# First row tiles prepared by 128-row block, two blocks' V products merged, and V's SiLU placed after the first U group

## The edit

- Loading and normalizing the first tile goes by block: the first two blocks of x are loaded ahead of Wv; mean and variance are formed for each block (`bn_stats`, `bn_aggr`), and each block has its own power on POOL.
- The rounded part and the remainder of x are taken from the transposes in PSUM, not from a copy in SBUF. Only the first tile is still copied for the sums; T1 and T2 read the second tile from PSUM, and T3 is formed by DVE from T2 and the first tile.
- Blocks 0 and 1 of V run their hi·hi and lo·hi matmuls together, then a transpose, then the matmuls on Wv's remainder. One of the five pieces of that remainder is formed by DVE instead of POOL.
- The transposes of the second tile are spread between V's blocks.
- ACT copies P1 of the first K group ahead of rounding T1 and T4. POOL forms the weight sums of the second K group ahead of T4.
- V's SiLU, eight instructions, moves behind `u_silus` of the first U group: four ahead of the copies of the transposed K, four behind them, and all ahead of the snapshot of the second U group.
- The throwaway matmuls go from 20 and 9 to 10, 1 and 6.
- The later layer norms use `bn_aggr` as well, and buffers of mean and scale are doubled.

```diff
-WARM_UP, WARM_UP_X = 20, 9
+WARM_UP = (10, 1, 6)
...
+            def load_x(i, blocks=range(NB)):
+                for b in blocks:
                     sp.dma_start(nat(i)[:, b, :], x[i * TILE + b * P:i * TILE + (b + 1) * P, :])\
                       .then_inc(x_loaded[i % 2][b], 16)
...
-            load_x(0)
-            load_wv(0)
+            load_x(0, range(0, 2))
+            load_half_wv(0, 0)
+            load_half_wv(0, 1)
+            load_x(0, range(2, NB))
+            load_x(1, range(0, 2))
             load_bv()
-            load_x(1)
+            load_x(1, range(2, NB))
...
-            def power(n):
-                pool.wait_ge(ln_veps, n + 1)
-                pool.tensor_tensor(rstd[:, :], veps[:, :], half[:, :], ALU.pow).then_inc(ln_rstd, 1)
+            def power(n, blocks=slice(0, NB)):
+
+                pool.wait_ge(ln_veps, NB * n + blocks.stop)
+                pool.tensor_tensor(rstd[:, n % 2, blocks], veps[:, n % 2, blocks], half[:, blocks], ALU.pow)\
+                    .then_inc(ln_rstd, blocks.stop - blocks.start)
...
-                    pool.wait_ge(w_split, parts(ring(gamma - 1), 4))
+                    pool.wait_ge(w_split, splits(ring(gamma - 1), 3))
...
                 b21, b12, b22 = (two(ra, o) for o in (1, 2, 3))
-                pool.wait_ge(x_copied, 2 * NB * (p + 1))
-                pool.tensor_tensor(two(rb, T3), b22, b12, ALU.subtract).then_inc(t_sum_pool, 1)
-                pool.wait_ge(t_sum_dve, 2 * p + 2)
+                if p == 1:
+                    pool.wait_ge(x_copied, copied(3, NB - 1))
+                    pool.tensor_tensor(two(rb, T3), b22, b12, ALU.subtract).then_inc(t_sum_pool, 1)
+                pool.wait_ge(t_sum_dve, (2, 5)[p])
                 pool.tensor_tensor(two(rb, T4), b21, two(rb, T2), ALU.subtract).then_inc(t_sum_pool, 1)
...
-            power(0)
-            wv_los(0)
-            power(1)
+            power(0, slice(0, 1))
+            power(0, slice(1, 2))
+            wv_los(0, (0, 2))
+            power(0, slice(2, 3))
+            wv_los(0, (3, 4))
+            power(0, slice(3, 4))
+            power(1, slice(0, 2))
+            power(1, slice(2, 4))
             weight_sums(group(0, K0))
             weight_los(group(0, K0), range(0, 3))
 
             for p in range(2):
                 if p == 0:
+                    weight_sums(group(0, K0 + 1))
                     token_sums(0)
                 else:
                     weight_sums(group(1, K0))
                     weight_los(group(1, K0), range(0, 3))
                 weight_los(group(p, K0), range(3, 4))
                 for j in range(1, GATE0 + 2):
-                    weights(group(p, j))
+                    if p == 0 and j == 1:
+                        weight_los(group(0, K0 + 1))
...
             def x_copy(i, b):
                 tokens = slice(b * P, (b + 1) * P)
+                if i == 0:
+                    act.wait_ge(x_split, b + 1)
                 act.wait_ge(tr_ready, NB * i + b + 1)
                 act.activation(half_of(ra, i % 2)[:, :, tokens],
...
-            def x_parts(i):
-                for b in range(NB):
-                    tokens = slice(b * P, (b + 1) * P)
-                    x_copy(i, b)
-                    act.wait_ge(x_copied, NB * i + b + 1)
-                    act.activation(xb_hi[i][:, :, tokens], half_of(ra, i)[:, :, tokens], ACT.Copy).then_inc(x_hi, 1)
...
+            def x_his(i, b):
+                tokens = slice(b * P, (b + 1) * P)
+                act.wait_ge(tr_ready, NB * i + b + 1)
+                act.activation(xb_hi[i][:, :, tokens], bank[b][:, :].rearrange("p (k n) -> p k n", k=NK), ACT.Copy)\
+                   .then_inc(x_hi, 1)
...
-            def t_his(p):
+            def t_his(p, ops=(T2, T3, T1, T4)):
                 if p == 1:
                     act.wait_ge(prod_done, prods(up(0, NCP - 1), 6))
-                for op in (T2, T3, T1, T4):
+                for op in ops:
                     if op == T2:
-                        act.wait_ge(t_sum_dve, 2 * p + 2)
-                    if op in (T3, T4):
-                        act.wait_ge(t_sum_pool, 2 * p + (1 if op == T3 else 2))
+                        act.wait_ge(t_sum_dve, (2, 5)[p])
+                    if op == T3 and p == 0:
+                        act.wait_ge(t_sum_dve, 3)
+                    if op == T3 and p == 1:
+                        act.wait_ge(t_sum_pool, 2)
+                    if op == T4:
+                        act.wait_ge(t_sum_pool, (1, 3)[p])
                     act.activation(two(xt_hi, op), two(rb, op), ACT.Copy).then_inc(t_hi, 1)
...
-            wv_his(0)
-            x_parts(0)
-            x_normals(1)
+            x_his(0, 0)
+            x_his(0, 1)
+            wv_his(0, range(0, 5))
+            x_copy(0, 0)
+            x_copy(0, 1)
+            x_his(0, 2)
+            x_his(0, 3)
+            x_copy(0, 2)
+            x_normals(1, range(0, 2))
+            x_copy(0, 3)
+            x_his(1, 0)
+            x_normals(1, range(2, NB))
+            x_his(1, 1)
             weight_his(group(0, K0), range(0, 3))
-            v_silus(0, range(0, 2))
-            x_parts(1)
-            v_silus(0, range(2, NB))
-            t_his(0)
-            v_silus(1, range(0, 3))
-
-            def snapshot(gamma):
-
-                act.wait_ge(prod_done, prods(gamma, 1))
-                if gamma >= 1:
-                    act.wait_ge(u2_done, gamma)
-                act.activation(p1[:, :], bank[BA][:, :], ACT.Copy).then_inc(p1_done, 1)
+            x_his(1, 2)
+            x_his(1, 3)
+            t_his(0, (T2, T3))
+            snapshot(group(0, K0))
+            t_his(0, (T1, T4))
+            weight_his(group(0, K0), range(3, 4))
+            weight_his(group(0, K0 + 1))
 
...
-                else:
-                    weight_his(group(0, K0), range(3, 4))
-                    snapshot(group(0, K0))
-                    v_silus(1, range(3, NB))
-                    weight_his(group(0, K0 + 1))
                 k_elus(p, 0, lambda: snapshot(group(p, K0 + 1)))
                 weight_his(group(p, U0))
                 k_elus(p, 1, lambda: snapshot(group(p, U0)))
                 weight_his(group(p, U0 + 1))
                 u_silus(p, 0)
+                if p == 0:
+                    v_silus(0, range(0, NB))
                 k_nats(2 * p)
+                if p == 0:
+                    v_silus(1, range(0, NB))
                 snapshot(group(p, U0 + 1))
                 weight_his(gate(p, 0))
                 u_silus(p, 1)
...
-            def ln_stats_of(n, source, arrived):
+            def ln_block(n, b, source):
+
+                dve.bn_stats(stats[:, n % 2, b, :], source).then_inc(ln_stats, 1)
+
+            def ln_moments_of(n, b):
+
+                dve.wait_ge(ln_stats, NB * n + b + 1)
+                dve.bn_aggr(moments[:, n % 2, b, :], stats[:, n % 2, b, :]).then_inc(ln_moments, 1)
+
+            def ln_veps_of(n, blocks):
+                dve.wait_ge(ln_moments, NB * n + blocks.stop)
+                dve.tensor_scalar(veps[:, n % 2, blocks], moments[:, n % 2, blocks, 1], EPS, None, ALU.add)\
+                   .then_inc(ln_veps, blocks.stop - blocks.start)
...
             def x_los(i, blocks):
                 for b in blocks:
                     dve.wait_ge(x_hi, NB * i + b + 1)
                     tokens = slice(b * P, (b + 1) * P)
-                    dve.tensor_tensor(xb_lo[i][:, :, tokens], half_of(ra, i)[:, :, tokens], f32(xb_hi[i][:, :, tokens]),
-                                      ALU.subtract).then_inc(x_split, 1)
+                    dve.tensor_tensor(xb_lo[i][:, :, tokens], bank[b][:, :].rearrange("p (k n) -> p k n", k=NK),
+                                      f32(xb_hi[i][:, :, tokens]), ALU.subtract).then_inc(x_split, 1)
...
+            def token_sums_at_start():
+
+                t1, t2 = (tokens_of(two(rb, op)) for op in (T1, T2))
+                dve.wait_ge(x_copied, copied(0, NB - 1))
+                dve.wait_ge(tr_ready, 2 * NB)
+                dve.tensor_tensor(t1, transposed_x1(0), tokens_of(two(ra, 0)), ALU.subtract).then_inc(t_sum_dve, 1)
+                dve.wait_ge(t_sum_dve, 1)
+                dve.tensor_tensor(t2, transposed_x1(1), t1, ALU.subtract).then_inc(t_sum_dve, 1)
+                dve.wait_ge(t_sum_dve, 2)
+                dve.tensor_tensor(two(rb, T3), two(rb, T2), two(ra, 0), ALU.subtract).then_inc(t_sum_dve, 1)
 
             def t_los(p, which=range(4)):
                 for n in which:
@@ -871,29 +949,45 @@
                     dve.wait_ge(t_hi, 4 * p + n + 1)
                     dve.tensor_tensor(two(xt_lo, op), two(rb, op), f32(two(xt_hi, op)), ALU.subtract).then_inc(t_split, 1)
 
+            def wv_lo_second():
+
+                k, part = V_PIECES[0][1]
+                dve.wait_ge(w_hi, parts(0, 2))
+                dve.tensor_tensor(wv_of(wop_lo, 0, k, part), raw_v(0, k)[:, part], f32(wv_of(wop_hi, 0, k, part)),
```

(177 more changed lines are left out.)

45 lines of the change are left out of this document (22 added, 23 removed).

## The computation

```python
# x: (1, 2048, 512); all weights of the first half are 512 x 512, HEADS = 16
xn = layernorm(x)                                  # no gain, no bias
q = k = elu(heads(xn @ Wqk + bqk))
v, u  = silu(xn @ Wv + bv), silu(xn @ Wu + bu)
kv    = einsum('bhnd,bhne->bhde', k, heads(v))
s     = (u * (layernorm(q @ kv) * ln_g + ln_b)) @ Wo + bo
g     = silu((silu(xn @ w_gate.T) * (xn @ w_up.T)) @ w_down.T)   # 2048 hidden
out   = x + s * g
```

## The kernel as it stood

| | |
|---|---|
| time, median of 3 runs | 713.29 us (713.16 to 713.74) |
| the profiled execution: time, span | 713.04 us, 711.1 us |
| PE busy | 697.0 us (98% of the span) |
| DVE, ACT, POOL busy | 450.3, 319.3, 402.7 us (63%, 45%, 57%) |
| share of PE in the chain that ended last | 90% |
| granted TensorE clock in 5 to 10, 10 to 15, 15 to 20, 20 to 25 us | 1.00, 0.70, 0.61, 1.00 of full speed |
| PE's waits from 45 to 95 us | one, 1.1 us, released by DVE |

### Profiler output for the unedited kernel

One profiled execution on the slowest core, in us unless ns is written; L12 is line 12 of the kernel. 1 busy time (PEld: TensorE's weight loads), 2 busy tenths in 40 slices (PEclk: granted clock), 3 DMA queues, 4 the chain that ended last, 5 costly groups with the idle time before them and its releaser, 6 DMA issues.

```text
span 711.1 us, 10186 instructions
## 1 busy us (share of the span) xinstructions
PE 697.0 (98%) x3722; PEld 580.8 (82%) x3722; DVE 450.3 (63%) x692; ACT 319.3 (45%) x560; POOL 402.7 (57%) x397
## 2 busy tenths in 40 slices
PE   6999999999999999998999999999999999999997
PEld 6887888888888888876888888888888888888786
DVE  6587346646665583678654375756586566758864
ACT  4769654343263445435388543344153414523340
POOL 4659797375654655537458777455754646423341
PEclk8999999999999999999999999999999999999999
DMA  6203531411201010203146350107102510433682
GB/s 206 76 30 127 191 122 37 177 32 64 85 31 59 30 60 31 81 10 103 30 148 231 108 196 30 60 31 265 60 31 65 202 60 30 147 119 114 251 297 109
DMA packets 21904, 73.54 MB, mean 103 GB/s; under 512 B 2784, under 2 KB 2784, under 8 KB 18912
## 3 DMA queue, kind: packets, MB, share of 16 engines
q1 hardware_dynamic: 21856, 72.89, 29.2%
HBM read 55.06 MB, written 17.83 MB: 103 GB/s over the span
## 4 chain that ended last, share of the span: by engine, by line
PE 90%; DVE 5%; POOL 2%; issue 1%; ACT 1%; DMA 1%; SPq 0%; POOLq 0%; DVEq 0%; ACTq 0%
PE bank L1166 28%; PE bank L1168 28%; PE bank L1167 28%; PE bank L1308 2%; POOL wop_lo L455 1%; PE bank L1258 1%; PE bank L1184 1%; PE bank L1317 1%; PE bank L1270 1%; DVE f L883 1%; DMA f<-in_x 1%; DVE xb_lo L1076 1%; DVE xb_lo L851 1%; PE bank L1173 1%; DVE xt_lo L872 1%
## 5 line engine op out<-in xcount | busy, mean ns | idle before, releaser
L444 POOL TENSOR_TENSOR wop_lo<-raw,wop_hi 128x512 fp32r<-128x512 f32 x80 | 82.9, 1036 | 136.7 <-ACT wop_hi L541 132.2
L1166 PE MATMUL bank<-xt_hi,wop_hi 128*128 128x512 f32 x352 | 137.1, 389 | 1.1 <-DVE u L918 1.1
L1167 PE MATMUL bank<-xt_lo,wop_hi 128*128 128x512 f32 x352 | 136.9, 389 | 0.0
L1168 PE MATMUL bank<-xt_hi,wop_lo 128*128 128x512 f32 x352 | 136.9, 389 | 0.0
L1053 DVE TENSOR_TENSOR f<-f,bank 128x512 f32<-128x512 f32 x112 | 77.0, 688 | 72.1 <-PE bank L1168 72.1
L1166 PE MATMUL bank<-xb_hi,wop_hi 128*128 128x512 f32 x272 | 107.5, 395 | 1.9 <-DVE hb L935 1.4
L1168 PE MATMUL bank<-xb_hi,wop_lo 128*128 128x512 f32 x272 | 105.9, 389 | 0.0
L1167 PE MATMUL bank<-xb_lo,wop_hi 128*128 128x512 f32 x272 | 105.9, 389 | 0.0
L444 POOL TENSOR_TENSOR wop_lo<-wsum,wop_hi 128x512 fp32r<-128x512 f32 x80 | 101.8, 1294 | 0.0
L1168 PE MATMUL bank<-h_hi,wd_lo 128*128 128x512 f32 x256 | 99.6, 389 | 0.0
L1166 PE MATMUL bank<-h_hi,wd_hi 128*128 128x512 f32 x256 | 99.6, 389 | 0.0
(11 more groups left out here) (118 smaller groups left out, 1157.1 us busy)
## 6 DMA issues: line engine op xcount, KB each, us to landing
raw<-in_w_in SPq DMA_DIRECT2D x40, 512.0 KB, 3.7
raw_down<-in_w_down SPq DMA_DIRECT2D x16, 512.0 KB, 3.4
q_dram<-rb SPq DMA_DIRECT2D x4, 1024.0 KB, 4.9
ra<-q_dram SPq DMA_DIRECT2D x4, 1024.0 KB, 7.2
ra<-u_dram SPq DMA_DIRECT2D x4, 1024.0 KB, 4.8
y_dram<-ra SPq DMA_DIRECT2D x3, 1024.0 KB, 9.2
f<-in_x SPq DMA_DIRECT2D x8, 256.0 KB, 6.0
raw<-in_w_v SPq DMA_DIRECT2D x4, 512.0 KB, 6.0
```

What stands on the lines that cost most here:

```text
L444: pool.tensor_tensor(wop(wop_lo, gamma, op, ops), src, f32(wop(wop_hi, gamma, op, ops)), ALU.subtract)\
L1166: pe.matmul(out, w[0], a[0], start=first, stop=False, skip_group_check=onto)
L1167: pe.matmul(out, w[0], a[1], start=False, stop=False, skip_group_check=onto)
L1168: return pe.matmul(out, w[1], a[0], start=False, stop=last, skip_group_check=onto)
```

## Timing with the edit

Faster: a run takes 0.69% less time than it did.

The kernel after takes 708.59 us (median of 4, 708.48 to 708.83) against 713.51 us for the kernel before (4 runs beside it, 713.16 to 713.90): 4.9 us less, a ratio of 0.9931 with a 95% interval of 0.9914 to 0.9948. The forecast was 710.4 us, with a range of 707.8 to 712.8. The profiled execution took 708.63 us with a span of 706.8 us; the profiled one of before took 713.04 us, so the traces account for 4.4 of the 4.9 us between the medians.

What follows compares the result with a forecast made beforehand. The prediction took TensorE to bound the kernel, with hardly a gap from its first V product. Its terms, 4.5 - 1.5 + 0.7 - 0.8 = 2.9 us off 713.3, gave 710.4 us, in 8 of 10 cases 707.8 to 712.8.

Steps and rivals of the forecast that it cites:

- V's first product needs only two prepared blocks: Start of the kernel: the first V product needs two normalized and split blocks, so it moves from 18.87 to near 10.5 us.
- the moved SiLU: Second U group: 4.6 us of SiLU against 3.1 us of slack, a new wait of 1.5 us, about half recovered; 0.8 us lost.
- 4.5 us of lead at the first K group: End of V: V ends near 38 us, 4.5 us earlier than the 42.50 us at which K began.
- 1.2 us a normalization: First tile's layer norm: the length per normalization used to put the first V product near 10.5 us.
- the steady stream: V products on TensorE: steady from about 18.6 us, with 24 of 96 done, at 0.23 us each.
- The low clock: Early V products: the clock may be low between the first sixteen matmuls and the steady stream; no size given.
- 1.5 us given back in the first K group: First K group: TensorE waits for T2 to T4 and returns about 1.5 us of the lead.
- DVE's longer list: First K group: it leans on DVE, whose sums now include T3; each sum or split takes 1.21 us.
- 0.7 us won at the second K group: Second K group: its weights, formed earlier, win back some 0.7 us.

## Looking back

### Why the prediction was right in direction, and which terms were off

**Right: V's first product needs only two prepared blocks, and what TensorE starts earlier comes off the end. This is the main cause.** The first V product moved from 18.87 to 9.14 us and the kernel from 713.51 to 708.59 us. With the first tile prepared in one piece again (and no throwaway matmuls behind its transposes), the kernel took 712.64 us, 0.9994 of before (0.9979 to 1.0009). V began at 15.91 us there and the first K group 2.3 us earlier than before, and the waits of that group and the moved SiLU gave this back: the rest of the change, its own losses included, adds up to nothing without the block-wise start. Part of what that start brings is the clock, which fell to half in the traced executions of both kernels that prepare the whole tile at once and not in that of the kernel after (last section). Running the first two blocks' V products together is part of that start: with them one after the other the kernel took 710.89 us, since TensorE waited 1.30 and 1.11 us for pieces of Wv's remainder.

**Wrong in size: 4.5 us of lead at the first K group; it was 7.72 us.** The step that failed took 1.2 us a normalization from the trace of before, where four took 4.78 us. That length belonged to its neighbour: POOL was splitting Wv at that time, and the four took between 0.55 and 1.50 us each. In the kernel after the first two ran without POOL's splits beside them and took 0.54 and 0.55 us, the other two 0.71 and 0.55 us; the first product came at 9.14 us instead of the forecast 10.5 us, and the steady stream, with 24 of the 96 products done, began at 16.30 us instead of 18.6 us. That is 2.3 of the 3.2 us. Most of the rest is the sum itself: from 18.6 us, 72 products at 0.23 us and 1.7 us of transposes (27.13 to 28.80 us in the kernel before) end near 36.9 us, not 38. With the whole tile prepared at once, beside POOL's splits again, four normalizations took 4.63 us. The low clock that the forecast allowed for during the first V products did not come: TensorE was granted full speed all through them.

**Too small: 1.5 us given back in the first K group; it was 3.34 us** (the lead fell from 7.72 to 4.38 us). The forecast blamed DVE's longer list, T3 among it. What sets the time is where that list can begin: at the second tile's last transposes, which stood at 28.87 us, no earlier than in the kernel before (there a stretch of 16 that starts at 27.13 us and lasts 1.91 us), and only two V blocks ahead of K instead of five. When they came 5.41 and 2.30 us later, with the whole tile prepared at once and with the two V blocks unmerged, the K groups came 5.4 and 2.3 us later; with these transposes one V block earlier the wait of 1.67 us was gone and the kernel took 706.19 us, by the ratios to before 1.6 us less than the kernel after. A second part is the split of T2, 2.82 us beside POOL's T4 and 1.22 us when T4 was held back; but T4 then slowed the splits behind it, the clock fell to half for some 3 us behind a wait, and that kernel took 709.99 us.

**Too small: 0.7 us won at the second K group; the lead rose by 1.57 us there** (4.38 to 5.95 us). Before, the copy of P1 came 4.68 us after that group's start (56.81 against 52.13 us), and DVE used it only at 58.43 us, behind its own share of the ELU, so TensorE waited 1.14 us; after, it came 1.56 us after it (49.31 against 47.75 us), with no wait. Before, ACT had waited 1.99 us for POOL's sums of the second group's weights ahead of the ELU; these sums, now ahead of T4, let ACT start the ELU as soon as its product is there. No run takes this part by itself. It isn't the SiLU: with that put back the lead rose by the same 1.57 us.

**Right in mechanism, too hopeful in size: the moved SiLU.** By the forecast, slack of 3.1 us against 4.6 us of work gave a wait of 1.5 us, of which half was said to be recovered. TensorE waited 0.92 us for the late copy, but the lead fell by 1.33 us from the fourth product of the second U group to the gate group (5.94 to 4.61 us), and nothing was recovered. With V's SiLU in its old place and all else as after, the kernel took 706.44 us, 6.6 us less than before beside it (713.03 us): this part of the change costs 1.6 to 2.1 us, the smaller number by the lead at 300 us, since the rest comes in a wait near the end that varied without the SiLU too.

The forecast 2.9 us and the measured 4.9 us (4.2 us at the last product of the two traces) are thus sums with large errors on both sides: 3.2 us too little at V, 1.8 us too little cost in the first K group, 0.9 us too little won at the second, and 0.5 to 0.9 us too little cost at the SiLU and the end. The direction was reasoned; that the time fell so near the forecast is in part luck, since these errors offset each other.

### What to carry to other kernels

When the first operand is ready earlier, follow the next operand too: here TensorE gained 7.7 us and then waited because the second tile's transposes, which feed DVE's longest list, had stayed where they were in time. Work moved off one engine's early list must be put against the slack at its new place; here ACT was idle early and had 3.1 us of slack later, so moving 4.6 us there cost 1.6 to 2.1 us. Don't take an instruction's length from a trace without seeing what the other engines did beside it, when the change takes those neighbours away.

### What the runs showed of the hardware

**DVE and POOL slow each other, and either may lose.** A DVE normalization took 0.54 us alone, and beside POOL's splits 0.71 us in the kernel after and up to 1.50 us before; a DVE split of 128x1024 took 1.21 us alone and 2.82 us beside T4; T4 itself took 3.43 us then and 2.38 us when it had been moved. Where T4 met a DVE sum or split with both inputs in SBUF, the one that began first kept its usual time: T3's sum (33.25 us) ahead of T4 (33.30 us, 3.43 us long), T4 ahead of T2's split (35.00 us, 2.82 us long); with T4 held back, T4 (36.47 us, 2.38 us long) ahead of T3's split (36.84 us, 3.09 us long); with the transposes earlier, T2's split (33.14 us, 1.21 us long) ahead of T4 (33.17 us, 3.43 us long). DVE's additions that read PSUM and one SBUF tensor took 0.68 us beside POOL as without it. The Trainium skill, "GPSIMD Engine Reference", section "1. Specifications", says that POOL's interface to SBUF is shared with VectorE and contends with DVE instructions that run in a two-port mode or read two tensors from SBUF. By that rule the split from PSUM is also a split that POOL can't slow; the traces agree, since after x's remainders took 0.69 us from PSUM, also beside POOL's sums of weights (the one at 30.14 us), and before three from SBUF took 4.09 us beside POOL's sum T3.

**The granted TensorE clock fell where the start left TensorE idle.** Windows of the kernel before and after; columns are the stretch, its length, busy time and count of PE, PEld, DVE, ACT and POOL, the granted clock, and DMA share and rate.

```profile
10.00:12.00 2.00, 1.22 (x8) 0.84 (x8) 2.00 (x2) 1.90 (x6) 2.00 (x2) 1.00 1.05 399
12.00:14.00 2.00, 1.21 (x5) 0.71 (x4) 2.00 (x2) 1.58 (x3) 2.00 (x3) 0.51 0.49 116
14.00:16.00 2.00, 1.74 (x8) 1.74 (x9) 2.00 (x3) 1.81 (x3) 1.92 (x2) 0.50 0.00 0
16.00:18.00 2.00, 2.00 (x12) 2.00 (x11) 2.00 (x4) 0.64 (x2) 0.00 (x0) 0.50 0.50 162
```

```profile
10.00:12.00 2.00, 2.00 (x11) 1.65 (x10) 1.93 (x5) 1.62 (x5) 2.00 (x2) 1.00 1.04 373
12.00:14.00 2.00, 1.41 (x9) 0.91 (x8) 1.93 (x5) 0.00 (x0) 2.00 (x4) 1.00 0.35 88
14.00:16.00 2.00, 2.00 (x12) 1.62 (x11) 1.80 (x6) 0.60 (x1) 0.65 (x2) 1.00 0.41 109
```

Before, TensorE did only four short sets of transposes between 8.02 and 15.17 us, and from about 12 to 18.5 us it was granted half its speed, 1.2 of 2.4 GHz; after, with V running from 9.14 us, it kept 2.4 GHz. With the first tile prepared as a whole, TensorE did nothing from 8.73 to 12.00 us and was granted half its speed from 14 to 16 us. In the low stretch of before the 18 throwaway records took 3.95 us, where 12 took 1.50 us after; at that rate 18 would take 2.25 us, so by an estimate from these rows some 1.7 us of the 9.73 us lead at V are the clock. Sixteen runs of before on one chip spread from 711.18 to 714.04 us, and the two fastest (711.18 and 711.89 us) were granted a mean of 0.999 and 1.000, most others 0.994 to 0.997; the four of after lie within 0.35 us of each other. The whole-tile kernel's four executions at 0.999 or 1.000 took 710.75 to 711.70 us. So, by an estimate from these few executions, some 2.2 to 3.3 us separate a start by the whole tile from the kernel after (708.59 us) where neither loses the clock, and the rest of the 4.9 us, 1.6 us or more, came with the lost clock. The match is not one to one (an execution of before at 0.998 took 713.85 us), and no run changes the clock alone.
